# One scan item a step later, the four-tile steps placed anew, and two logarithms in one instruction

## What was changed

In the plan of a body the second item's 13 parts each stand one slot later (the last body has a plan of its own and keeps it). A group's 16 score tiles still go to steps 2 to 6, three to a step and four to one of them; that one was step 2 in every group, and is now step 2, 4, 6 or 3 for the first to fourth group. The denominator and the sigmoid's sum of an item lie side by side in one buffer, VectorE adds the 1 while it caps the sum, and ScalarE takes the logarithm of both in one instruction of 1024 elements a partition, and the exponential that inverts them in another.

```diff
-WITHIN = [(-3, -3, -2, -1, 0, 0, 1, 1, 1, 2, 2, 3, 4), (1, 2, 3, 4, 5, 5, 6, 6, 5, 7, 8, 9, 10),
+WITHIN = [(-3, -3, -2, -1, 0, 0, 1, 1, 1, 2, 2, 3, 4), (2, 3, 4, 5, 6, 6, 7, 7, 6, 8, 9, 10, 11),
...
-    share, spare = divmod(SM_N, last + 1 - first)
-    s = step - first
-    return list(range(s * share + min(s, spare), (s + 1) * share + min(s + 1, spare)))
+    share = SM_N // (last + 1 - first)
+    fuller = (2, 4, 6, 3)[g]
+    begin = (step - first) * share + (step > fuller)
+    return list(range(begin, begin + share + (step == fuller)))
...
-        sig = sb("sig", [P, 2, T])
         eu = sb("eu", [P, 2, T])
-        den = sb("den", [P, 2, T])
+        den_sig = sb("den_sig", [P, 2, 2, T])
+        den, sig = den_sig[:, :, 0, :], den_sig[:, :, 1, :]
...
-                        pool.wait_ge(sig_inv, item.n_x + 1)
+                        pool.wait_ge(inv_done, item.n + 1)
...
                     act.wait_ge(sig_capped, n_x + 1)
-                    nc.scalar.activation(sig[:, s], sig[:, s], ACT.Ln, bias=1.0).then_inc(sig_logged, 1)
                 act.wait_ge(den_done, n + 1)
-                nc.scalar.activation(den[:, k], den[:, k], ACT.Ln).then_inc(den_logged, 1)
-                if not item.second:
-                    act.wait_ge(sig_logged, n_x + 1)
-                    nc.scalar.activation(sig[:, s], sig[:, s], ACT.Exp, scale=-1.0).then_inc(sig_inv, 1)
+                both = den[:, k] if item.second else den_sig[:, k]
+                nc.scalar.activation(both, both, ACT.Ln).then_inc(den_logged, 1)
                 act.wait_ge(den_logged, n + 1)
-                nc.scalar.activation(den[:, k], den[:, k], ACT.Exp, scale=-1.0).then_inc(inv_done, 1)
+                nc.scalar.activation(both, both, ACT.Exp, scale=-1.0).then_inc(inv_done, 1)
...
-                    nc.vector.tensor_scalar(sig[:, s], sig[:, s], SIG_CAP, None, ALU.min).then_inc(sig_capped, 1)
+                    nc.vector.tensor_scalar(sig[:, s], sig[:, s], SIG_CAP, 1.0, ALU.min, ALU.add).then_inc(sig_capped, 1)
```

More of the change, by code:

```diff
@@ L359, in program @@
         x_res_used, pool_passed, sp_passed = sem("x_res_used"), sem("pool_passed"), sem("sp_passed")
-        k_exp, sig_capped, ek_capped, sig_logged, sig_inv = (sem(n) for n in (
-            "k_exp", "sig_capped", "ek_capped", "sig_logged", "sig_inv"))
+        k_exp, sig_capped, ek_capped = (sem(n) for n in (
+            "k_exp", "sig_capped", "ek_capped"))
         ekv_done, fwd_done, scaled, bwd_done = (sem(n) for n in ("ekv_done", "fwd_done", "scaled", "bwd_done"))
```

## The computation

```python
def cond(r, k, v, w, u, time_emb):              # both scans: k = v = fside
    tf = sigmoid(sum(time_emb, -1))
    decay = exp(-exp(w)) * (0.5 + 0.5 * tf)
    ek = exp(min(k, 30)); ekv = ek * v
    nf, df = scan_forward(decay, ekv), scan_forward(decay, ek)
    nb, db = scan_backward(decay, ekv), scan_backward(decay, ek)
    euk = exp(min(u + k, 30))
    num = nf + nb - ekv + euk * v
    den = df + db - ek + euk
    return sigmoid(r) * (num / max(den, 1e-8)) * (0.8 + 0.2 * tf)

x = x + attn(cond(x, fside, fside, w1, u1, cond_512), ...)   # softmax(q k^T) v and splats
x = x + ffn(cond(x, fside, fside, w2, u2, cond_512), ...)    # sign(W) * mean|W|, bias
```

## The kernel as it stood

| what | value |
|---|---|
| median of three runs | 782.11 us (781.97 to 782.74) |
| the profiled execution's own time | 780.95 us |
| its span, first to last instruction | 779.2 us |
| busy: PE, DVE, ACT, POOL | 665.8, 591.3, 426.2, 90.3 us |
| groups 1 to 4 of body 1 (from 313 us) | 19, 32, 33 and 33 us |
| one projection matmul of 128x512, mean | 0.61 us |
| mean granted clock of TensorE | 0.972 of full speed |

### Its profile

The page is one execution under the profiler, slowest core; times in us unless marked ns, Lnnn a source line. Parts: engine busy times, 40 slices in busy tenths (PEclk is TensorE's granted clock), DMA queues, the critical chain, the costliest instruction groups (busy, mean ns, idle before and its releaser), DMA issues. The chain is left out here.

```text
span 779.2 us, 8644 instructions
## 1 busy us (share of the span) xinstructions
PE 665.8 (85%) x2970; PEld 292.3 (38%) x2970; DVE 591.3 (76%) x846; ACT 426.2 (55%) x611; POOL 90.3 (12%) x75
## 2 busy tenths in 40 slices
PE   2367988898989997899989997899988997898996
PEld 1134443233433455243433454233433354233244
DVE  3898888897768779887877788887877788575633
ACT  3456554556554554866554553866564453744633
POOL 3142211100000111210000111110000010000000
PEclk9988989799999999999999999999999999999999
DMA  9411350124030501243130410242140410323011
GB/s 252 168 37 45 81 122 15 40 56 109 28 85 25 136 27 29 68 95 97 39 82 28 124 39 15 82 95 64 32 95 15 109 40 5 83 50 81 1 41 54
DMA packets 64475, 52.39 MB, mean 67 GB/s; under 512 B 8240, under 2 KB 49456, under 8 KB 64432
## 3 DMA queue, kind: packets, MB, share of 16 engines
q1 hardware_dynamic: 53728, 47.37, 23.5%
q10 hardware_dynamic: 10704, 4.47, 2.3%
HBM read 22.33 MB, written 4.19 MB: 34 GB/s over the span
## 5 line engine op out<-in xcount | busy, mean ns | idle before, releaser
L1434 DVE TENSOR_REDUCE maxima<-scratch 128x1 f32<-128x512 f32 x256 | 171.6, 685 | 63.3 <-PE scratch L686 59.8
L1117 ACT ACTIVATE probs<-unit 128x1024 f32<-128x1024 f32 x128 | 130.1, 1020 | 135.6 <-PE unit L703 123.0
L686 PE MATMUL scratch<-stack 96*128 96x512 f32 x256 | 144.0, 576 | 16.7 <-DVE maxima L1434 11.9
L719 PE MATMUL mix_v<-probs,v_sb 128*32 128x512 f32 x512 | 139.1, 624 | 9.9 <-ACT probs L1117 8.9
L722 PE MATMUL mix_s<-probs,sum_w 128*32 128x512 f32 x512 | 139.0, 624 | 0.0
L562 POOL TENSOR_TENSOR num<-num,kt_sb 128x512 f32<-128x512 f32 x32 | 49.7, 1552 | 564.5 <-DVE num L1296 564.5
L703 PE MATMUL unit<-stack 97*128 97x512 f32 x256 | 93.7, 450 | 6.1 <-ACT v_sb L1054 2.6
L686 PEld LDWEIGHTS scratch<-stack 96*128 96x128 f32 x256 | 48.3, 190 | 123.9 <-issue 63.2
L703 PEld LDWEIGHTS unit<-stack 97*128 97x128 f32 x256 | 44.3, 194 | 58.6 <-issue 40.0
L635 PE MATMUL unit<-wv_sb,h_all 128*128 128x512 f32 x128 | 65.4, 609 | 0.0
L623 PE MATMUL unit<-h_all,wq_sb 128*128 128x512 f32 x104 | 55.4, 614 | 4.7 <-ACT x L1037 3.2
(11 more groups left out here) (191 smaller groups left out, 1009.7 us busy)
## 6 DMA issues: line engine op xcount, KB each, us to landing
stack<-parts SPq DMA_DIRECT2D x192, 128.0 KB, 2.4
f_in<-in_fside_BxSxS SPq DMA_DIRECT2D x32, 256.0 KB, 3.0
x_in<-in_x SPq DMA_DIRECT2D x16, 256.0 KB, 3.6
x_res<-in_x SPq DMA_DIRECT2D x16, 256.0 KB, 2.8
out<-x ACTq DMA_DIRECT2D x16, 256.0 KB, 2.4
wq_sb<-in_L_attn_Wq SPq DMA_DIRECT2D x1, 1024.0 KB, 6.3
wk_sb<-in_L_attn_Wk SPq DMA_DIRECT2D x1, 1024.0 KB, 8.1
ratio<-in_L_ffn_weight SPq DMA_DIRECT2D x1, 1024.0 KB, 9.2
```

Of the source, the lines that this page charges most:

```text
L686: nc.tensor.matmul(dst[:], head[:, 0, P * t:P * t + P], head[:, 1, :], start=True, stop=True).then_inc(full, 1)
L719: nc.tensor.matmul(mix_v[64 * pr + D * j:64 * pr + D * j + D, :], v_sb[:, t, D * h:D * h + D], probs[:, slot(g, s), j, :], start=(t == 0), ...
L1117: nc.scalar.activation(probs[:, slot(g, s)], use.mem[:], ACT.Exp, scale=SCALE).then_inc(use.free, 1)
L1434: nc.vector.tensor_reduce(maxima[:, g % 2, i:i + 1], use.mem[:], AX.X, ALU.max).then_inc(use.free, 1)
```

## Timing with the edit

The edit cost 1.6% of the run time.

The changed kernel took 794.5 us (median of four executions; 792.43 to 798.77) against 782.42 us for the kernel before: a ratio of 1.0161, 95% interval 1.0126 to 1.0196. It is 12 us slower, where 2 us faster was forecast.

What follows compares the result with a forecast made beforehand. TensorE was taken to set the pace, with 27.8 us of its waits as the ceiling of what better placement can return. The terms -3.8 - 1.0 + 2.0 + 0.8 = -2.0 us gave 780.1 us, range 775.0 to 785.5.

Steps and rivals of the forecast that it cites:

- one denser step of ScalarE in the first group: ScalarE's first group gets one denser step from the change; charged 0.8 us.
- The strongest way to the other side: Quotient slips a step, about 4 us; TensorE waits some 2 us in two bodies, gain on maxima stays away: 787 us.
- The four-tile steps: Moved to steps with fewer scans, they return a fifth of TensorE's 18.9 us waits on maxima: 3.8 us off.
- the fused logarithms: On ScalarE, at most 0.5 us off per item, 8 us over 16; mostly where it waits anyway, so 1 us off.
- GpSimd's later product: Sigmoid's inverse waits for wide instructions, product about 0.8 us later, VectorE waits for it: 2.0 us charged.

## Review

### Why the prediction was wrong

The forecast was 780.1 us, 2 us faster; the kernel took 794.5 us for 782.4, a ratio of 1.016, so the sign was wrong too.

**Main cause.** The second scan item of a body, run one step (one slot of the plan) later, costs 15.6 us: with its old plan put back, and all else of the change kept, the kernel took 778.9 us. It costs 18 us when it is the only change (800.4 us). Its inverse falls into slot 10 of a body, in which ScalarE also copies the turned (transposed) input of the body's fourth item out of PSUM, and runs ahead of that copy; its quotient falls into the step in which the next batch's projection needs it. In bodies 1 and 2 (and for the copy alone in body 0 too, 1.9 us) TensorE therefore waits 1.90 us for the bank and then 1.44 us for the quotient within two steps, and between and behind these waits its granted clock is 0.50 from 346 to 355 us in body 1. The second group of body 1 lost 7.0 us by the starts of its probabilities: TensorE is idle for 3.4 us in it instead of 0.9, and the same 134 matmuls take 35.6 instead of 31.1 us. So 2.5 us are waiting and 4.5 us are slower matmuls; four projection products, for one, took 3.78 us from first start to last end instead of 1.88 us. The same group of body 2 lost 5.6 us, 2.5 and 3.1 us. With the copy put first and the projections started a step later, both waits are gone, the clock of both groups is back at 1.00, their loss is nothing and the kernel takes 782.2 us. Of the 12.3 us that this gives back, some 4.5 are what the later projections give with the old plan of the second item too (774.4 for 778.9 us), so the two waits are about half of the 15.6 us. Either of the two edits by itself leaves one of the waits (789.9 us with the copy first, 786.9 us with the projections a step later).

**The step that failed.** The forecast charged the later item 0.8 us, for one denser step of ScalarE in the first group, and its sum held nothing for the second group, where 12.6 us were lost in bodies 1 and 2. It priced the move by what ScalarE has to do more in that step, not by who waits at the new place. Item by item the plan shows the collision: an inverse in slot 9 shares ScalarE with no other item's part, in slot 10 it shares it with the fourth item's copy, and the kernel has ScalarE do a slot's parts in a fixed order. That the copy behind it keeps one of the two PSUM banks which turned tiles and score tiles share was not looked at.

**The strongest way to the other side was the right one, but too small.** It had the quotient slip into the step that needs it, a wait of some 2 us in two bodies, and 787 us. The wait was measured, 1.4 us in each of two bodies. What the estimate left out were the wait for the copy ahead of it, and that the time of a wait is not all that it costs: behind it the matmuls ran at half rate. It also had the quotient needed about a microsecond before the projection is copied out at 346.51 us; in the kernel before, the products that read it start two microseconds before that:

```profile
344.52 1.02 PE L623 MATMUL unit<-h_all,wq_sb 128*128 128x512 f32 x2
```

**The dense first group was mis-sized.** Of the late item's loss 2.0 and 1.7 us fell in the first groups of bodies 1 and 2, 3.7 us for the 0.8 us charged. In the denser step ScalarE inverts the first item and takes the second item's exponentials, and TensorE waits 1.89 us for probabilities there, for 0.85 before. A second wait stood nowhere in the sum: TensorE used to turn the second item's inputs while ScalarE was still copying out the last body's results; it now does so a step later (from 316.18 us), and stands idle for 2.04 us before the body's first mixing products, for 0.41 before. The granted clock of this group is 0.92, for 1.00. Kernel before, then kernel after:

```profile
311.84 0.66 PE L599 MATMUL scratch<-ident,x_in 128*128 128x128 f32 x4
...
314.41 0.62 PE L719 MATMUL mix_v<-probs,v_sb 128*32 128x512 f32 x2 [0.41 <-ACT probs L1117]
...
323.64 0.62 PE L719 MATMUL mix_v<-probs,v_sb 128*32 128x512 f32 x2 [0.85 <-ACT probs L1117]
...
314.54 0.82 PE L720 MATMUL mix_v<-probs,v_sb 128*32 128x512 f32 x2 [2.04 <-ACT probs L1115]
...
325.38 0.75 DVE L1364 SCALAR_TENSOR_TENSOR h_all<-num,decays,den_sig 128x512 f32<-128x512 f32 x1 [5.31 <-POOL num L568]
...
325.98 0.62 PE L720 MATMUL mix_v<-probs,v_sb 128*32 128x512 f32 x2 [1.89 <-ACT probs L1115]
```

VectorE's wait for GpSimd's product grew too, from 1.22 to 5.31 us, but TensorE waits for nothing of VectorE's in this group.

**What was right, taken together.** The four-tile steps, the fused logarithms and GpSimd's later product were summed to -3.8 - 1.0 + 2.0 = -2.8 us; without the later item they measured 778.9 for 782.5 us, a ratio of 0.994 (0.991 to 0.997). The split was not tested, and that the sum comes close is in part luck: the waits of TensorE on maxima at the score tiles and the turned maxima went only from 18.9 to 17.3 us in that kernel, less than the 3.8 us counted, so how much of the gain is the placement's stays open. The 8 us that the fused logarithms were taken to save at most were not there to save: added up by their durations the four narrow instructions are 2.5 us an item, but they overlap, and took 2.18 us from first start to last end (320.49 to 322.67 us in the kernel before), for 2.15 us of the two wide ones (341.87 to 344.02 us after). GpSimd's product starts 2.22 us after the first of them, for 1.74 before: 0.5 us later, where 0.8 was counted. That the fused logarithms make the quotient late enough to cost the time is out, as they are in this faster kernel.

**What stays open.** With both waits gone the late item still costs 7.8 us (782.2 us, for 774.4 us with the same later projections and the old plan of the second item). About 4.1 us of it were found in the traces, in the first groups of bodies 1 and 2 and the second group of body 0. In the first groups TensorE still waits for probabilities, 4.2 us for 2.5 in body 1, but no run took these waits away, so that they are the cause there is not shown; the rest was not traced to one.

### To carry to other kernels

When a part of a pipelined item moves by one step, list what each engine does in the new step in its own order, and who holds a buffer until that work is done: here a copy of 0.57 us, put behind two instructions of 1.06 us, held a PSUM bank that the bottleneck engine needed. Look up which step first reads the item's result; a plan without slack there turns a step's delay into a wait of the bottleneck. And when two waits stand one behind the other, removing one shows only part of the loss, so remove both, with a control that has the same edit without the change.

### What the runs showed of the hardware

Short waits of TensorE cost more than their length here: 2.5 us more of waiting in the second group of body 1 came with 4.5 us more in the same matmuls, at a granted clock of 0.50 (1.2 GHz) from 346 to 355 us, and in body 2 with 3.1 us more. With the copy put first, the clock fell to 0.50 within a single wait of 2.2 us. With the projections a step later the wait for the copy, 2.1 us, stayed in bodies 1 and 2; the granted clock of that group is 1.00 in body 1 and 0.91 in body 2, so not every such wait does this. The Trainium skill ("TensorE: Matmul & The Clock Gate", section "HAM oscillation — how this bites in real kernels") tells of a kernel whose waits between bursts of matmuls send the engine back to half rate, so that the next burst starts slow. By that the trace agrees: a pair of projection products behind the waits took 2.08 for 1.02 us.

VectorE and GpSimd got in each other's way: capping a tile took 1.38 us while GpSimd's sum ran from 337.55 us for 1.63 us, and 0.43 us with GpSimd idle (kernel after, timeline):

```profile
337.55 1.63 POOL L563 TENSOR_TENSOR num<-num,kt_sb 128x512 f32<-128x512 f32 x1 [12.32 <-DVE num L1294]
...
338.09 1.38 DVE L1346 TENSOR_SCALAR den_sig<-den_sig 128x512 f32<-128x512 f32 x1
```

The capping ended at 339.47 us, 0.29 us after the sum (339.18 us). In this execution 15 of the 17 instructions that only cap or floor a tile and that met GpSimd's work took 1.37 to 1.50 us, and the 63 others at most 0.43 us. The Trainium skill ("SBUF — State Buffer", section "🔬 SBUF: two separate sides") describes a pair of ports that VectorE and GpSimd hold exclusively, one blocking the other. The 1.38 us fit that.
